# Two 3x3 convolutions in fp16 on TensorE: part of the 64x64 waves of a pass recut into 64x32 pieces, the next pass begun inside this one, a lag of 4 instead of 3

## The edit

- In passes where both z and y are half precision (`dense`), the pass follows an order of its own. Two of the six own pieces of image a become 64x32 products inside the tail: the last term of z (its `TIP_A` piece in the first tail wave, its `MIDDLE` piece in the last), and the first term of y of the *next* pass (`begin_second`, at the end of this one). The rest is five sets of four 64x64 matmuls and five of eight 64x32.
- The tail starts with pieces of image a only; the wait for image b's own pieces comes one wave and a half later. A new semaphore `tails` orders the last z piece behind the tails of the same bank.
- A matmul count of 60 in such a pass instead of 56.
- ScalarE evacuates y ahead of h in an iteration; it was h ahead of y.
- LAG is 4 instead of 3, in all stages; the ring depths stay.
- Three semaphores of the guess of the scale are merged into two.

```diff
--- before.py
+++ after.py
@@ -61,7 +61,7 @@
 BLANK = padded_tiles(X0, SWEEPS)
 EDGE = padded_tiles(FIRST, EXACT)
 
-LAG = 3
+LAG = 4
 
 
 XR, XYR, XS, HC, YR, OR, RR, DR = 5, 3, 5, 6, 3, 2, 2, 2
@@ -673,6 +673,7 @@
     own_a = sem("own_a")
     own_b = sem("own_b")
     front = sem("front")
+    tails = sem("tails")
     z_conv = sem("z_conv")
     y_conv = sem("y_conv")
     z_masked = sem("z_masked")
...
@@ -1056,13 +1055,13 @@
                 act.wait_ge(sweep_in, 16)
                 act.wait_ge(bias1m_set, 1)
                 act.wait_ge(pads, 2)
+            u = t - LAG - 1
+            if 0 <= u < N and steps[u].m is not None:
+                bounded_y(steps[u])
             if 1 <= t <= N and not steps[t - 1].exact:
                 bounded_relu(steps[t - 1])
             if t + 3 < N and steps[t + 3].exact:
                 high(steps[t + 3])
-            u = t - LAG - 1
-            if 0 <= u < N and steps[u].m is not None:
-                bounded_y(steps[u])
             u = t - LAG + 1
             if 0 <= u < N and steps[u].o is not None:
                 start_second(steps[u])
@@ -1092,7 +1091,30 @@
             at = 15 + (quad.n % XG * 4 + 2 * (pair % 2) + image) * PITCH + k
             return x16[:, at:at + W]
 
-        def one_pass(u, v, owns, fronts):
+        def step(t):
+            return steps[t] if 0 <= t < N else None
+
+        def second(t):
+            return steps[t - LAG] if t >= LAG and not steps[t - LAG].last else None
+
+        def dense(u, v):
+            return u is not None and v is not None and not u.exact and not v.exact
+
+        def tails_upto(u):
+
+            return sum(2 - w.last for w in steps[:u.s + 1] if dense(w, second(w.s)))
+
+        def begin_second(v):
+
+            p2_free(pe, v.before)
+            pe.wait_ge(bh_done, v.k + 1)
+            to, h = bank(P2, v.s)[:, 0, :], taps(hh, v.s % HC, 0, 0)
+            for cols, upper, lower in ((TIP_A, Q0, Q2), (MIDDLE, Q1, Q3)):
+                kernel = w_sweep[:, CONV2, 0, cols]
+                product(UPPER, upper, to, kernel, h, first=True)
+                product(LOWER, lower, to, kernel, h, first=True)
+
+        def one_pass(u, v, following, begun, owns, fronts):
 
             z_exact, y_exact = u is not None and u.exact, v is not None and v.exact
             whole, tip = u is not None and not (u.exact and u.last), u is not None and u.exact and u.last
@@ -1236,6 +1258,87 @@
                         z_tails(j, done=z_conv if j == nz - 1 else None)
                 return owns, fronts + 4
 
+            residual = v is not None and not v.exact
+            x_int, x_str = w_pass[:, X_INT], w_pass[:, X_STR]
+            if residual:
+                here, below = plan.quad(v), plan.quad(v, 1)
+                pass_a, pass_b = x_taps(here, v.pair, 0, 1), x_taps(here, v.pair, 1, 1)
+                npass_a, npass_b = x_taps(below, v.pair, 0, 1), x_taps(below, v.pair, 1, 1)
+
+            if dense(u, v):
+                last = nz - 1
+
+                def y_own(j, image, done=None):
+                    conv, cols, P = ((CONV2, OWN_A, ya), (CONV2_TURNED, OWN_B, yb))[image]
+                    kernel = w_of(y_terms, j, conv, cols)
+                    product(UPPER, LOW, P, kernel, h_of(j, image), first=j == 0, done=done)
+                    product(LOWER, HIGH, P, kernel, h_of(j, image), first=j == 0, done=done)
+
+                def z_own(j, image, done=None):
+                    cols, P = ((OWN_A, za), (OWN_B, zb))[image]
+                    kernel = w_of(z_terms, j, CONV1, cols)
+                    product(LOWER, LOW, P, kernel, x_of(j, image), first=j == 0, done=done)
+                    product(UPPER, HIGH, P, kernel, x_of(j, image), first=j == 0, done=done)
+
+                def z_tail_a(j, done=None):
+                    kernel = w_of(z_terms, j, CONV1, NEXT)
+                    product(UPPER, Q1, za, kernel, x_of(j, 0), last=j == last, done=done)
+                    if more:
+                        product(LOWER, Q3, za, kernel, x_of(j, 0, 1), last=j == last, done=done)
+
+                def z_tail_b(j):
+                    kernel = w_of(z_terms, j, CONV1, NEXT)
+                    product(UPPER, Q0, zb, kernel, x_of(j, 1), last=j == last)
+                    if more:
+                        product(LOWER, Q2, zb, kernel, x_of(j, 1, 1), last=j == last)
+
+                if not begun:
+                    y_own(0, 0)
+                z_own(0, 0)
+                y_own(1, 0)
+                z_own(1, 0, done=own_a)
+                y_own(2, 0, done=own_a)
+                z_own(0, 1)
+                y_own(0, 1)
+                z_own(1, 1)
+                y_own(1, 1)
+                z_own(2, 1, done=own_b)
+                y_own(2, 1, done=own_b)
+                owns += 4
+                next_tiles()
+                pe.wait_ge(own_a, owns)
+                y_tail_a(0)
+                z_tail_a(0)
+                kernel = w_of(z_terms, last, CONV1, TIP_A)
+                product(LOWER, Q0, za, kernel, x_of(last, 0), last=True)
+                product(UPPER, Q2, za, kernel, x_of(last, 0), last=True)
+                product(LOWER, Q2, ya, x_int, pass_a, last=True)
+                product(UPPER, Q0, ya, x_int, pass_a, last=True)
+                y_tail_a(1)
+                z_tail_a(1)
+                pe.wait_ge(own_b, owns)
+                y_tail_b(0)
+                z_tail_b(0)
+                y_tail_a(2)
+                z_tail_a(2, done=tails)
+                y_tail_b(1)
+                z_tail_b(1)
+                product(LOWER, Q1, ya, x_str, npass_a, last=True)
+                product(UPPER, Q3, ya, x_str, pass_a, last=True)
+                product(LOWER, Q3, yb, x_int, pass_b, last=True)
+                product(UPPER, Q1, yb, x_int, pass_b, last=True)
+                y_tail_b(2)
+                z_tail_b(2)
+                product(LOWER, Q0, yb, x_str, npass_b, last=True, done=y_conv)
+                product(UPPER, Q2, yb, x_str, pass_b, last=True, done=y_conv)
+                pe.wait_ge(tails, tails_upto(u))
+                kernel = w_of(z_terms, last, CONV1, MIDDLE)
+                product(LOWER, Q1, za, kernel, x_of(last, 0), last=True, done=z_conv)
+                product(UPPER, Q3, za, kernel, x_of(last, 0), last=True, done=z_conv)
+                if following is not None:
+                    begin_second(following)
+                return owns, fronts
+
             for j in range(max(nz, ny)):
                 if j < ny:
                     kernel, end = w_of(y_terms, j, CONV2, OWN_A), own_a if j == ny - 1 else None
...
@@ -1299,10 +1395,11 @@
         pe.wait_ge(pads, 1)
         owns = fronts = 0
         for t in range(N + LAG):
-            one = steps[t] if t < N else None
-            two = steps[t - LAG] if t >= LAG and not steps[t - LAG].last else None
+            one, two = step(t), second(t)
+            following = second(t + 1) if dense(one, two) and dense(step(t + 1), second(t + 1)) else None
+            begun = dense(one, two) and dense(step(t - 1), second(t - 1))
             if one is not None or two is not None:
-                owns, fronts = one_pass(one, two, owns, fronts)
+                owns, fronts = one_pass(one, two, following, begun, owns, fronts)
 
     @block.vector
     def _(dve):
```

More of the change, by code:

```diff
@@ L691, in run_main @@
     f_stored = [sem(f"f_stored{i}") for i in range(2)]
-    guess_part = sem("guess_part")
     guessed = sem("guessed")
-    guess_out = sem("guess_out")
-    guess_in = sem("guess_in")
+    guess_moved = sem("guess_moved")
     bx_in = [sem(f"bx_in{i}") for i in range(XG)]
@@ L865, in _ @@
             if t == 2 * GUESS + LAG + 2:
-                sp.wait_ge(guess_part, 1)
-                sp.dma_start(g_scr.rearrange("a p -> p a"), guess[:, 0:1]).then_inc(guess_out, 16)
+                sp.wait_ge(guessed, 1)
+                sp.dma_start(g_scr.rearrange("a p -> p a"), guess[:, 0:1]).then_inc(guess_moved, 16)
             if t == 2 * GUESS + LAG + 3:
-                sp.wait_ge(guess_out, 16)
-                sp.dma_start(rt[:, 0, 0, 0:128], g_scr.broadcast_to([128, 128])).then_inc(guess_in, 16)
+                sp.wait_ge(guess_moved, 16)
+                sp.dma_start(rt[:, 0, 0, 0:128], g_scr.broadcast_to([128, 128])).then_inc(guess_moved, 16)
             if t == fit_at.base:
@@ L1259, in one_pass @@
             next_tiles()
[L1260 to L1265, removed]
             pe.wait_ge(own_a, owns)
@@ L1470, in _ @@
                 nc.vector.tensor_reduce(guess[:, 0:1], maxes[:, 0:2 * GUESS], op=ALU.max, axis=AX.X
-                                        ).then_inc(guess_part, 1)
+                                        ).then_inc(guessed, 1)
             if t == 2 * GUESS + LAG + 6:
-                dve.wait_ge(guess_in, 16)
+                dve.wait_ge(guess_moved, 32)
                 nc.vector.tensor_reduce(guess[:, 1:2], rt[:, 0, 0, 0:128], op=ALU.max, axis=AX.X).then_inc(guessed, 1)
```

(2 more changed lines are left out.)

## The computation

```python
def _L0_conv_ref(x, w1, b1, w2, b2):
    out = _conv2d_same(x, w1, b1)
    out = jax.nn.relu(out)
    out = _conv2d_same(out, w2, b2)
    return out + x

def _L1_conv_ref(x):
    x_left = jnp.pad(x[..., :W - 1], ((0, 0), (0, 0), (0, 0), (1, 0)))
    xc = x - x_left
    In_max = jnp.abs(xc).max()
    x1 = part_quant1(xc, In_max, BIT, en=1)
    ...            # blocks of 8x8 of image 0: least squares on two channels, rr
    return rr + x_left
```

## Where the time went without the edit

| | before |
|---|---|
| time, median of 3 (lowest to highest) | 1827.3 us (1826.87 to 1829.82) |
| the profiled execution: time; span of its slowest core | 1826.25 us; 1824.4 us |
| spans of the eight cores | 1789.5 to 1824.4 us, mean granted clock 0.980 to 0.986 |
| PE busy, matmuls | 1678.2 us (92%), 35716 |
| DVE busy | 1563.0 us (86%) |
| POOL busy | 1369.0 us (75%) |
| ACT busy | 1322.1 us (72%) |
| HBM | 218 GB/s over the span |

### Profiler output for the unedited kernel

One profiled execution on the slowest core, in us unless ns is written; L12 is line 12 of the kernel. 1 busy time (PEld: TensorE's weight loads), 2 busy tenths in 40 slices (PEclk: granted clock), 3 DMA queues, 4 the chain that ended last, 5 costly groups with the idle time before them and its releaser, 6 DMA issues.

```text
span 1824.4 us, 78393 instructions; the slowest of 8 cores (1789.5 to 1824.4 us)
## 1 busy us (share of the span) xinstructions
PE 1678.2 (92%) x35716; PEld 740.9 (41%) x35716; DVE 1563.0 (86%) x1001; ACT 1322.1 (72%) x1364; POOL 1369.0 (75%) x882
## 2 busy tenths in 40 slices
PE   6998999999999999999999998989999888988895
PEld 3443443443444344434443333333444444444442
DVE  4886999979887989698887987978987889988996
ACT  4655887887888788878878676777888846655653
POOL 1235888988898989978998776878888277576475
PEclk8999999999999999999999999999999999999998
DMA  6895876669666966787667988988985488686674
GB/s 188 235 246 101 129 106 99 94 100 153 99 91 96 163 95 96 105 144 103 96 94 114 195 161 159 196 164 160 201 142 75 129 266 254 215 280 206 241 224 153
DMA packets 184865, 281.35 MB, mean 154 GB/s; under 512 B 14640, under 2 KB 145872, under 8 KB 184528
## 3 DMA queue, kind: packets, MB, share of 16 engines
q0 software_dynamic: 122496, 121.65, 47.1%
q1 hardware_dynamic: 61760, 154.61, 26.7%
q10 hardware_dynamic: 272, 0.00, 0.0%
HBM read 349.47 MB, written 48.39 MB: 218 GB/s over the span
## 4 chain that ended last, share of the span: by engine, by line
PE 77%; issue 9%; POOL 6%; ACT 2%; DVE 2%; DMA 2%; SPq 1%; POOLq 0%; ACTq 0%; DVEq 0%
PE P L1082 77%; POOL ot_a L920 3%; POOL early_a L909 3%; DMA bsum_a<-in_brows 1%; DMA xy_a<-in_own 1%; DVE xl_a L1314 1%; DVE hl_a L1324 1%; DMA out<-ot_a 0%; SPq L772 0%; ACT hh_a L1025 0%; ACT xh_a L986 0%; DVE yt_a L1338 0%; ACT y_a L1035 0%; ACT hh_a L1029 0%; ACT P L992 0%
## 5 line engine op out<-in xcount | busy, mean ns | idle before, releaser
L1082 PE MATMUL P<-x_a,w_a 64*32 64x512 f16 (+1 forms) x14736 | 1221.0, 381 | 30.7 <-issue 29.0
L1082 PE MATMUL P<-hh_a,w_a 64*64 64x512 f16 (+1 forms) x10944 | 1131.9, 382 | 22.7 <-issue 14.2
L943 POOL TENSOR_TENSOR early_a<-y_a 128x1024 f16<-128x1024 f16 x456 | 866.4, 1908 | 190.9 <-ACT y_a L1035 143.2
L1082 PEld LDWEIGHTS P<-hh_a,w_a 64*64 64x64 f16 (+1 forms) x10944 | 420.2, 98 | 665.0 <-issue 407.3
L1029 ACT ACTIVATE hh_a<-P,bias_a 128x1024 f16<-128x1024 f32 x400 | 445.7, 1114 | 224.6 <-PE P L1082 223.5
L1357 DVE TENSOR_REDUCE most_d_a<-early_a 128x1 f32<-128x2048 f16 x228 | 520.3, 2282 | 96.8 <-POOL early_a L943 96.5
L1349 DVE TENSOR_REDUCE most_x_a<-x_a 128x1 f32<-128x2048 f16 x232 | 528.3, 2279 | 0.5
L1082 PEld LDWEIGHTS P<-x_a,w_a 64*32 64x32 f16 (+1 forms) x14736 | 473.5, 97 | 98.0 <-issue 52.8
L1035 ACT ACTIVATE y_a<-P,bias_a 128x1024 f16<-128x1024 f32 x456 | 507.8, 1114 | 1.7 <-PE P L1082 1.7
L909 POOL TENSOR_TENSOR early_a<-yt_a 128x1024 f32<-128x1024 f32 x64 | 124.7, 1950 | 242.1 <-DVE yt_a L1338 138.7
L1082 PE MATMUL P<-hh_a,wh_a 64*32 64x512 f16 (+1 forms) x1644 | 252.5, 390 | 25.1 <-DVE hl_a L1324 15.9
(11 more groups left out here) (108 smaller groups left out, 1171.8 us busy)
## 6 DMA issues: line engine op xcount, KB each, us to landing
x_a<-in_x POOLq DMA_DIRECT2D x232, 512.0 KB, 6.4
xt_a<-in_x SPq DMA_DIRECT2D x72, 512.0 KB, 7.1
xy_a<-in_own SPq DMA_DIRECT2D x64, 512.0 KB, 7.7
out<-ot_a SPq DMA_DIRECT2D x64, 512.0 KB, 4.6
rt_a<-rr_scratch SPq DMA_DIRECT2D x40, 512.0 KB, 9.0
y_scratch<-yt_a SPq DMA_DIRECT2D x16, 512.0 KB, 7.5
ot_a<-y_scratch SPq DMA_DIRECT2D x16, 512.0 KB, 6.7
rr_scratch<-xt_a SPq DMA_DIRECT2D x64, 64.0 KB, 6.1
```

What stands on the lines that cost most here:

```text
L943: nc.gpsimd.tensor_tensor(out=d16[:, u.m % DC, :, :], in0=y[:, :, 1:W + 1], in1=y[:, :, 0:W], op=ALU.subtract).then_inc(bd_done, 1)
L1082: mm = nc.tensor.matmul(P[to, :], kernel[rows, :], src[rows, :], start=first, stop=last, skip_group_check=True)
```

## Forecast, written ahead of the run

It took TensorE to bound the half-precision pass, about 1250 of 1824 us. Savings by stretch, plus 3 us for the lag: 1827 - 57 - 26 - 10 - 7 + 3 = 1730 us, range 1690 to 1778 us.

## Measured

The kernel now needs 4.0% more time.

| | before | after |
|---|---|---|
| time, median of 4 (lowest to highest) | 1828.01 us (1826.87 to 1829.82) | 1900.82 us (1890.70 to 1905.12) |
| ratio (95% interval) | | 1.0398 (1.0369 to 1.0428) |
| the profiled execution; span of its slowest core | 1826.25; 1824.4 us | 1905.12; 1903.3 us |
| mean granted clock of the cores | 0.980 to 0.986 | 0.971 to 0.979 |
| PE busy, matmuls | 1678.2 us, 35716 | 1707.5 us, 37596 |

What follows compares the result with a forecast made beforehand.

Steps and rivals of the forecast that it cites:

- the pass shrinks to 2.25 us: TensorE's undisturbed half-precision pass: ten waves of 0.22 us plus 0.05 for what remains, 0.36 us less than 2.61.
- 2.47 us instead of 2.73, limited by the other engines: Mean half-precision pass, 400 to 1000 us: ScalarE, VectorE and GpSimd allow only 0.26 us less, 57 us over 220 passes.
- the longer lag costs 2 to 4 us: At the seams: h and y of the exact steps stand one step further apart, costing 2 to 4 us.
- the way to the other side: Half-precision passes: loads and fetch of 7% more matmuls set the pace, stalls cancel saved waves, lag added: 1832 us; slower 0.07.

## Afterwards

### Why the prediction was wrong

It forecast 1730 us (1690 to 1778) and the kernel took 1900.8 us.

**Main cause: TensorE's instruction stream.** The change needs more instructions for the same work: 60 matmuls with 60 weight loads and one more wait a pass, for 56 and 56. TensorE receives its program in blocks of 16 KiB, 256 instructions, over the DMA engines that also load x. In the half-precision stage such a block came only every 6.1 us (49 in 300 us), and again and again it came late: TensorE stood still in the middle of a pass, at the end of a block, and went on 1.3 to 1.6 us after the next one had landed. The changed kernel got 48 blocks in the same stretch and made fewer passes of them, 2.96 us each for 2.73. Four measurements show it. Of 582 such stalls of over 0.6 us in the kernel after, 576 stand within one instruction of the same place modulo 256. Nine more instructions a pass that do nothing (waits that are always fulfilled), put into the kernel before, made it 3.1% slower (57 us), without lengthening the undisturbed pass. With the loads of x cut to an eighth the same instructions cost 0.8% (0 to 1.7%), and the changed kernel took 1779.6 us, as much as the kernel before so thinned (1783.3). And the changed kernel cut back to 56 matmuls, in its own order and with its lag and order of evacuation, took 1818.5 us, 0.2% less than the kernel before, with an interval that reaches equality.

**The term "the pass shrinks to 2.25 us"** failed, and was the first half of the error. It took as removed the slipped wave (image b's tails started one wave behind those of image a) and both bubbles at the changes between 64x64 and 64x32 pieces; the new order still has both changes of shape in every pass. Measured, the undisturbed pass went from 2.61 to 2.57 us. Leaving the 64x64 waves and coming back to them cost 0.33 us each with the new order too, where a wave is 0.22, and the new wait ahead of the last z piece, 0.15 us of its weight load, cost about 0.1 us more in the tail. The slipped wave was gained and most of it was spent again. Even with everything else as forecast this was worth 0.05 us a pass, 21 us over 455 passes, not the 100 us that the forecast took off.

**The term "2.47 us instead of 2.73, limited by the other engines"** failed with it. It took the busy time of the other engines as all that could hold TensorE up. The sum had no term for what already stood between the mean pass (2.73) and the undisturbed one (2.61), and none for its growth. It was mostly the blocks of instructions that landed after TensorE had run dry: 51 us lost a core before, 110 after, between 125 and 1375 us. That difference of 59 us is the greatest part of the 73 us that were measured.

**Clock.** Behind some long stalls the clock fell. After a gap of 3.56 us the next 64x64 waves started 0.43 us apart instead of 0.22, as the timeline of the kernel after shows:

```profile
633.87 0.56 PE L1081 MATMUL P<-x_a,w_a 64*32 64x512 f16 x4 [3.56 <-issue]
...
634.97 0.63 PE L1081 MATMUL P<-x_a,w_a 64*64 64x512 f16 x2
...
635.40 0.63 PE L1081 MATMUL P<-x_a,w_a 64*64 64x512 f16 x2
```

That is the level of 1.2 GHz in place of 2.4. The granted clock stood at half for 46 us a core, for 13 before; half of the 33 more, up to 16 us, is lost. The prediction had no term for it. With these two and the shorter pass the sum is 59 + 16 - 21 = 54 of 73 us. It counts only up to 1375 us, while the stage of the slower kernel ran on: in that window the kernel before made 450 passes and the kernel after 424. Taken per pass and over all 455 passes the same three are 67 + 18 - 21 = 64 us. The rest was not split further.

**The term "the longer lag costs 2 to 4 us"** is not seen: the lag together with the order of evacuation, and nothing else, gave 1822.6 us, 0.57% less than before (0.38 to 0.75%). The lag was not run by itself, and the trace does not say why the two gain.

**What was right** is the way to the other side: loads and the fetch of a program with 7% more matmuls setting the pace, with 1832 us. The mechanism was this one. Its price was 70 us too small, since it let the stalls only cancel the saved waves, and the saved waves were hardly there; and its chance of 7% for slower was far too low for a stage in which the chain of waits already showed gaps of 2 us that nothing released.

The Trainium skill (Runtime: NRT & Kernel Launch, Instruction fetch mechanics) describes the refill in 16 KiB blocks of 256 instructions, and the packets here agree (16.4 KB each). It also calls the cost of a block boundary mostly hidden and gives TensorE room for 2048 instructions. Here the measurement decides: the kernel after had 90 late blocks a core, and in no run did the fetch of a block start with more than 271 instructions left in store.

### What to carry to other kernels

Where TensorE runs many short matmuls beside heavy loads, count its instructions as a resource of their own, weight loads and lone waits among them: two 64x32 products in place of one 64x64 double the instructions for the same cells. The sign in a profile is "issue" gaps of 1 to 4 us in the middle of a run without waits, a fixed number of instructions apart. Compare the instruction packets per microsecond before and after with the number of passes, and ask what fills the DMA queues when such a gap ends. Fewer instructions, or less DMA traffic beside them, may be worth more than a fuller array.

### What the runs showed of the hardware

- Nine more instructions a pass on TensorE's queue, fulfilled waits, left the undisturbed pass at 2.613 us and still cost 3.1%, 57 us in all; with the loads of x cut to an eighth, 0.8% (0 to 1.7%).
- A block of instructions took 0.9 to 1.4 us on its DMA engine, with full and with thinned loads, and TensorE went on 1.3 to 1.6 us after it had landed. What grew with the loads was the time until its packet started: it began 209 instructions ahead of the end of the running block in the median of the kernel before with thinned loads, 136 with full ones.
- Cutting the loads of x to an eighth took 49 us from the kernel before and 121 us from the changed one, though neither kernel's TensorE waited for x in any long gap.
